# Five output projections and their norms as one block each, tile by tile, with matmuls on constants

### What is the reference?

```python
def _self_output(h, residual, w, b, g, be):
    h = h @ w + b
    h = h + residual
    mu = jnp.mean(h, axis=-1, keepdims=True)
    var = jnp.mean(jnp.square(h - mu), axis=-1, keepdims=True)
    return (h - mu) * jax.lax.rsqrt(var + LN_EPS) * g + be
...
x = x + _L0_attn_ref(_layernorm(x, axis=-1), ...)    # ends in out @ Wout
x = x + _L0_ffn_ref(_layernorm(x, axis=-1), ...)
x = x + _L1_xattn_ref(_layernorm(x, axis=-1), ...)   # ends in out @ w_proj
x = x + _L1_attn_ref(_layernorm(x, axis=-1), ...)    # ends in out @ WO
x = x + _L1_ffn_ref(_layernorm(x, axis=-1), ...)
```

### What was edited?

`project_and_normalize` takes the place of `out_projection` and the `norm_phase` behind it at five places. Each tile of 128 tokens is transposed, projected, added, normalized and transposed back by itself. The bias is added to the residual on GpSimd. A first square root stands at the head of ScalarE's program. TensorE gets matmuls on constants (`stay_busy`, and 16 of them at the head of each remaining norm that ends in transposes). The block that issued the loads of the later weights is gone: those loads are issued in the first such block, and those of layer 1 in `experts0`, behind its own early loads.

```diff
@@ -185,20 +185,18 @@
         "L0_xattn_so_g", "L0_xattn_so_be", "L0_xattn_fo_b", "L0_xattn_fo_g", "L0_xattn_fo_be", "L0_attn_norm_w"]
-def begin_loading(pr, st, names):
-    nc = pr.nc
+def loading_of(pr, st, names):
     loaded = pr.sem(st, "weights_loaded")
     for name in names:
         k, m = pr.inp[name].shape
         pr.w[name] = pr.sb(st, name, [P, k // P, m])
-    with nc.Block() as block:
-        @block.sync
-        def _(sp):
-            for name in names:
-                sp.dma_start(pr.w[name][:, :, :], pr.inp[name].rearrange("(c p) n -> p c n", p=P)).then_inc(loaded, 16)
-    return loaded, 16 * len(names)
+    def issue(sp):
+        for name in names:
+            sp.dma_start(pr.w[name][:, :, :], pr.inp[name].rearrange("(c p) n -> p c n", p=P)).then_inc(loaded, 16)
+    return (loaded, 16 * len(names)), issue
 def wait_for(pr, loading):
@@ -663,6 +661,9 @@
+BUSY_MATMULS = 16
 def norm_phase(pr, src, dst, dstT=None, gain=None, shift=None, add=None, rms=None):
     nc = pr.nc
@@ -738,6 +739,8 @@
             if dstT is not None:
                 @block.tensor
                 def _(pe):
+                    for _ in range(BUSY_MATMULS):
+                        pe.matmul(ps_t[:, 0, :], pr.cb("identb"), pr.constsb[:, 0:N], start=True, stop=True)
                     pe.wait_ge(done, NT)
                     for c in range(C):
                         for t in range(NT):
@@ -833,52 +836,123 @@
                 load_back(NJ - 1)
-def out_projection(pr, src_tile, K, weight, bias, residual, dst):
+def project_and_normalize(pr, src_tile, K, weight, bias, residual, total, gain=None, shift=None, ahead=lambda sp: None):
     nc = pr.nc
+    dst, dstT = pr.xn, pr.xT
     with ExitStack() as st:
-        srcT = pr.sb(st, "srcT", [P, K, N])
-        tmp = pr.sb(st, "tmp", [P, NT, D])
-        ps_t = pr.ps(st, "ps_t", [P, 2, N])
-        ps_o = pr.ps(st, "ps_o", [P, NT, D])
-        turned, copied, made, steps = (pr.sem(st, n) for n in ("turned", "copied", "made", "steps"))
+        srcT = pr.sb(st, "srcT", [P, NT, K * P])
+        added = residual if bias is None else pr.sb(st, "added", [P, NT, D])
+        centred = pr.sb(st, "centred", [P, NT, D])
+        stats = pr.sb(st, "stats", [P, NT, 6])
+        mv = pr.sb(st, "mv", [P, NT, 2])
+        std = pr.sb(st, "std", [P, NT])
+        rstd = pr.sb(st, "rstd", [P, NT])
+        first_root = pr.sb(st, "first_root", [P, 1])
+        ps_t = pr.ps(st, "ps_t", [P, 2, 512])
+        ps_o = pr.ps(st, "ps_o", [P, NT, 512])
+        ps_x = pr.ps(st, "ps_x", [P, 2, C, 2 * P])
+        turned, copied, made, bias_added, steps, var_ready, std_ready, done, x_turned = (pr.sem(st, n) for n in (
+            "turned", "copied", "made", "bias_added", "steps", "var_ready", "std_ready", "done", "x_turned"))
         with nc.Block() as block:
+            @block.sync
+            def _(sp):
+                ahead(sp)
+            @block.gpsimd
+            def _(pool):
+                if bias is not None:
+                    for t in range(NT):
+                        nc.gpsimd.tensor_tensor(added[:, t, :], residual[:, t, :], bias[:, :], ALU.add).then_inc(
+                            bias_added, 1)
             @block.tensor
             def _(pe):
-                for c in range(K):
-                    if c >= 2:
-                        pe.wait_ge(copied, c - 1)
-                    for t in range(NT):
-                        mm = pe.transpose(ps_t[:, c % 2, t * P:(t + 1) * P], src_tile(t, c), pr.cf("ident"))
+                def turn(t):
+                    if t >= 2:
+                        pe.wait_ge(copied, t - 1)
+                    for c in range(K):
+                        mm = pe.transpose(ps_t[:, t % 2, c * P:(c + 1) * P], src_tile(t, c), pr.cf("ident"))
                     mm.then_inc(turned, 1)
-                pe.wait_ge(copied, K)
+                def project(t):
+                    pe.wait_ge(copied, t + 1)
+                    for c in range(K):
+                        mm = pe.matmul(ps_o[:, t, 0:D], srcT[:, t, c * P:(c + 1) * P], weight[:, c, :],
+                                       start=(c == 0), stop=(c == K - 1))
+                    mm.then_inc(made, 1)
+                def stay_busy(bank, n):
+                    for _ in range(n):
+                        pe.matmul(bank, pr.cb("identb"), pr.constsb[:, 0:512], start=True, stop=True)
+                turn(0)
+                turn(1)
+                stay_busy(ps_x[:, 1, :, :].rearrange("p c n -> p (c n)"), 3)
                 for t in range(NT):
-                    for c in range(K):
-                        mm = pe.matmul(ps_o[:, t, :], srcT[:, c, t * P:(t + 1) * P], weight[:, c, :],
-                                       start=(c == 0), stop=(c == K - 1))
-                mm.then_inc(made, 1)
+                    project(t)
+                    if t + 2 < NT:
+                        turn(t + 2)
+                for t in range(NT):
+                    stay_busy(ps_t[:, 0, :], 3)
+                    pe.wait_ge(done, t + 1)
+                    for c in range(C):
+                        mm = pe.transpose(ps_x[:, t // 2, c, (t % 2) * P:(t % 2 + 1) * P], dst[:, t, c * P:(c + 1) * P],
+                                          pr.cf("ident"))
+                    mm.then_inc(x_turned, 1)
             @block.scalar
             def _(act):
-                for c in range(K):
-                    act.wait_ge(turned, c + 1)
-                    nc.scalar.copy(srcT[:, c, :], ps_t[:, c % 2, :]).then_inc(copied, 1)
+                def root(t):
+                    act.wait_ge(var_ready, t + 1)
+                    nc.scalar.activation(std[:, t:t + 1], std[:, t:t + 1], ACT.Sqrt).then_inc(std_ready, 1)
+                def copy_x(pair):
+                    act.wait_ge(x_turned, 2 * pair + 2)
+                    nc.scalar.copy(dstT[:, :, pair * 2 * P:(pair + 1) * 2 * P], ps_x[:, pair, :, :])
+                nc.scalar.activation(first_root[:, :], pr.cf("parity")[:, 0:1], ACT.Sqrt)
+                for t in range(NT):
+                    act.wait_ge(turned, t + 1)
+                    nc.scalar.copy(srcT[:, t, :], ps_t[:, t % 2, 0:K * P]).then_inc(copied, 1)
+                for t in range(NT - 1):
+                    root(t)
+                copy_x(0)
+                root(NT - 1)
+                copy_x(1)
             @block.vector
             def _(dve):
                 v = nc.vector
-                dve.wait_ge(made, 1)
-                if bias is None:
-                    v.tensor_tensor(dst[:, :, :], ps_o[:, :, :], residual[:, :, :], ALU.add)
-                else:
-                    v.tensor_tensor(tmp[:, :, :], ps_o[:, :, :], bc(bias[:, :], 1, NT), ALU.add).then_inc(steps, 1)
-                    dve.wait_ge(steps, 1)
-                    v.tensor_tensor(dst[:, :, :], tmp[:, :, :], residual[:, :, :], ALU.add)
+                link = Chain(dve, steps)
+                def moments(t):
+                    dve.wait_ge(made, t + 1)
+                    if bias is not None:
+                        dve.wait_ge(bias_added, t + 1)
+                    link(v.tensor_tensor(total[:, t, :], ps_o[:, t, 0:D], added[:, t, :], ALU.add))
+                    link(v.bn_stats(stats[:, t, :], total[:, t, :]))
+                    link(v.bn_aggr(mv[:, t, :], stats[:, t, :]))
+                    v.tensor_scalar(std[:, t:t + 1], mv[:, t, 1:2], LN_EPS, None, ALU.add).then_inc(var_ready, 1)
+                def normalize(t):
+                    if gain is not None:
+                        link(v.scalar_tensor_tensor(out=centred[:, t, :], in0=total[:, t, :], scalar=mv[:, t, 0:1],
+                                                    in1=gain[:, :], op0=ALU.subtract, op1=ALU.mult))
+                    dve.wait_ge(std_ready, t + 1)
+                    link(v.reciprocal(rstd[:, t:t + 1], std[:, t:t + 1]))
+                    if gain is not None:
+                        v.scalar_tensor_tensor(out=dst[:, t, :], in0=centred[:, t, :], scalar=rstd[:, t:t + 1],
+                                               in1=shift[:, :], op0=ALU.mult, op1=ALU.add).then_inc(done, 1)
+                    else:
+                        v.tensor_scalar(dst[:, t, :], total[:, t, :], mv[:, t, 0:1], rstd[:, t:t + 1],
+                                        ALU.subtract, ALU.mult).then_inc(done, 1)
+                moments(0)
+                for t in range(1, NT):
+                    moments(t)
+                    normalize(t - 1)
+                normalize(NT - 1)
 def cross_attention(pr, buffers):
@@ -1768,7 +1842,7 @@
     link(v.tensor_tensor(sel, gt, eq, ALU.add))
-def experts0(pr, xn, xT, residual, dst, next_cross):
+def experts0(pr, xn, xT, residual, dst, next_cross, ahead):
     nc, inp = pr.nc, pr.inp
@@ -2470,14 +2545,14 @@
                 cross.open_queries(st)
                 project_context(pr, cross)
                 cross_attention(pr, cross)
-            later_weights = begin_loading(pr, l0, LATER_WEIGHTS)
```

(26 more changed lines are left out.)

### What does the profiler show before the change?

One profiled execution on the slowest core, in us unless ns is written; L12 is line 12 of the kernel. 1 busy time (PEld: TensorE's weight loads), 2 busy tenths in 40 slices (PEclk: granted clock), 3 DMA queues, 4 the chain that ended last, 5 costly groups with the idle time before them and its releaser, 6 DMA issues. The chain is left out here.

```text
span 1895.5 us, 35714 instructions
## 1 busy us (share of the span) xinstructions
PE 1657.8 (87%) x12064; PEld 989.1 (52%) x12064; DVE 1129.2 (60%) x1947; ACT 853.4 (45%) x1734; POOL 180.0 (9%) x271
## 2 busy tenths in 40 slices
PE   7999969999999969658948999359999999978697
PEld 3444425444444436336827888225444544445587
DVE  5677758888888827246440000258888888735211
ACT  2222217777777737213421111017777777735222
POOL 1322210000000000001122000300000000000000
PEclk9999979999999979878967999669999999999699
DMA  5577675444344220000086999534433444130242
GB/s 183 177 214 199 194 154 117 68 67 62 59 61 66 34 100 1 1 1 0 1 213 209 314 311 331 162 53 68 68 61 58 64 66 66 18 91 1 67 134 78
DMA packets 146008, 198.68 MB, mean 105 GB/s; under 512 B 26104, under 2 KB 119136, under 8 KB 139548
## 3 DMA queue, kind: packets, MB, share of 16 engines
q1 hardware_dynamic: 142324, 193.54, 42.4%
q0 software_dynamic: 1536, 2.17, 0.4%
q10 hardware_dynamic: 2064, 1.87, 0.3%
HBM read 159.08 MB, written 43.11 MB: 107 GB/s over the span
## 5 line engine op out<-in xcount | busy, mean ns | idle before, releaser
L1122 DVE TENSOR_REDUCE top<-ps 128x1 f32<-128x1024 f32 x512 | 603.5, 1219 | 83.8 <-PE ps L1012 70.7
L1110 ACT ACTIVATE probs<-ps 128x512 f32<-128x512 f32 x1024 | 558.5, 600 | 204.3 <-PE ps L1033 191.9
L1033 PE MATMUL ps<-qst,kst 105*128 105x256 bf16 x2048 | 354.3, 276 | 7.7 <-DVE qst L1134 2.4
L1012 PE MATMUL ps<-kst,qst 105*128 105x512 bf16 x1024 | 317.1, 393 | 34.8 <-POOL qst L966 28.5
L1033 PEld LDWEIGHTS ps<-qst,kst 105*128 105x128 bf16 x2048 | 170.2, 100 | 228.1 <-ACT probs L1110 85.9
L1047 PE MATMUL ps_o<-probs,vst 128*32 128x256 f32 x4096 | 274.1, 385 | 2.3 <-ACT probs L1110 2.3
L1047 PEld LDWEIGHTS ps_o<-probs,vst 128*32 128x32 f32 x4096 | 106.8, 109 | 113.4 <-issue 51.5
L1012 PEld LDWEIGHTS ps<-kst,qst 105*128 105x128 bf16 x1024 | 90.1, 99 | 102.3 <-issue 59.8
L1962 PE MATMUL ps_h<-xe,wgu 128*128 128x80 f32 x1024 | 126.5, 284 | 3.4 <-ACT xe L2013 1.9
L1962 PEld LDWEIGHTS ps_h<-xe,wgu 128*128 128x128 f32 x1024 | 123.4, 201 | 4.7 <-ACT xe L2013 2.3
L488 PE MATMUL ps_k<-ctxT,wk 128*128 128x512 f32 x256 | 121.7, 598 | 2.6 <-DVE square_weights L653 2.6
(11 more groups left out here) (333 smaller groups left out, 1789.4 us busy)
## 6 DMA issues: line engine op xcount, KB each, us to landing
kst<-kd SPq DMA_DIRECT2D x384, 128.0 KB
kd<-kp SPq DMA_DIRECT2D x64, 384.0 KB, 2.8
wgu<-in_L_ffn_wg_dram SPq DMA_DIRECT2D x32, 512.0 KB, 4.8
wgu<-in_L_ffn_wu_dram SPq DMA_DIRECT2D x32, 512.0 KB, 6.6
wd<-in_L_ffn_wd_dram SPq DMA_DIRECT2D x32, 512.0 KB, 6.7
w<-in_L_ffn_w_dram SPq DMA_DIRECT2D x16, 1024.0 KB, 5.5
ctx_sb<-in_ctx_dram SPq DMA_DIRECT2D x16, 512.0 KB, 6.0
vd<-square_weights SPq DMA_DIRECT2D x16, 512.0 KB, 4.1
```

What stands on the lines that cost most here:

```text
L1012: mm = pe.matmul(ps1[:, slot1(m, u), x * 512:(x + 1) * 512], qst[:, m, qt * P:(qt + 1) * P], kst[:, m, c * W1 + x * 512:c * W1 + (x + 1) * ...
L1033: mm = pe.matmul(ps2[:, SCORES2[u], x, :], kst[:, m, kt * P:(kt + 1) * P], qst[:, m, :], start=True, stop=True)
L1110: nc.scalar.activation(probs[:, u % SLOTS, :, :], ps2[:, SCORES2[u], :, :], ACT.Exp).then_inc(probs_ready, 1)
L1122: v.tensor_reduce(top[:, b, u // NC1, u % NC1:u % NC1 + 1], ps1[:, slot1(m, u), :], AX, ALU.max).then_inc(mx, 1)
```

### How fast was the old version?

| | |
|---|---|
| median of 3 runs | 1901.1 us (1899.52 to 1904.48) |
| the profiled execution | 1897.33 us, span 1895.5 us |
| TensorE matmuls busy | 1657.8 us (87%) |
| VectorE busy | 1129.2 us (60%) |
| ScalarE busy | 853.4 us (45%) |
| the last norm's transposes begin | 1751.89 us |

### What was predicted before the run?

The prediction took TensorE to wait for a serial chain where the change acts. Its terms, 24 + 6 + 5 - 4 - 1 = 30 us, gave 1871 us, with a range of 1859 to 1885 us.

### Did it help?

Faster: a run takes 1.7% less time than it did.

The changed kernel takes 1868.43 us (median of 4 runs, 1864.94 to 1872.63) against 1900.31 us for the kernel before in the same comparison; the ratio is 0.983 with a 95% interval of 0.9804 to 0.9857, so 1.7% less and clear of noise. The profiled execution has a span of 1863.1 us against 1895.5 us, 32.4 us less.

What follows compares the result with a forecast made beforehand.

Steps and rivals of the forecast that it cites:

- 24 us from five joined blocks: At the five projection-and-norm places: two with gain 6.5 us each, two plain 3.5 us each, one behind clamped attention 4 us.
- 6 us from two blocks of issues: Ahead of the first place and behind the clamped attention: removing the blocks that issue weight loads gives 6 us more.
- 5 us by the clock: At the five places: a TensorE that has just worked runs transposes and next first matmuls faster, about 1 us each.
- 4 us in the experts: First experts stage: six weights stand in the queue ahead of its rows, a loss put at 4 us.
- 1 us ahead of layer 1's queries: Short norm ahead of layer 1's queries: the 16 constant matmuls may hold it up by 1 us.
- VectorE would work on a tile while TensorE projects the next: In the new joined blocks: VectorE's work on one tile overlaps TensorE's projection of the next; part of the 24 us.
- Behind the last projection about 2.5 us would be left without gain and 4.5 us with it: Joined blocks' tail: about one tile's chain, some 2.5 us without gain; 4.5 us with it, VectorE needing about 2 us per tile.
- Only two of eight transposes and half of the last copies would stay in the tail: Joined blocks' tail: of eight transposes, 1.97 us in all, only two stay, with half of the last copies.
- 6.5 us at each place with gain, 3.5 us at each plain one of layer 1, 4 us behind the clamped attention: The five joined places: the gain expected at each of two with gain, two plain and one behind clamped attention, 24 us together.
- The strongest way to the other side: Joined blocks gain nothing through dearer small operations and constants; experts start 8 us later: about 1908 us; chance of slower 0.03.

### Why was the prediction right?

The forecast was 1871 us, as 24 us from five joined blocks, 6 us from two blocks of issues, 5 us by the clock, less 4 us in the experts and 1 us ahead of layer 1's queries. The kernel took 1868.43 us, from 1900.31 us. The direction and the size came out, but the sum held partly by luck, because terms missed on both sides.

The main cause of the outcome is that VectorE's addition and norm of one tile run beside TensorE's projection of the next ones. With VectorE made to wait for all four tiles, and nothing else changed, the kernel took 1887.41 us: 19 of the 32 us were gone, and in its profile the five places grew by 18.9 us. At the two places where both executions were granted the full clock until the last projection, VectorE began 3.0 us later and the place took 3.6 and 4.0 us longer. Without this overlap the five places took 89.5 us against 96.7 us in the kernel before, and the two blocks that only issued loads make up 6.8 of these 7.2 us. Leaving out the matmuls on constants cost 10 us (1878.47 us), putting the blocks of issues back 5 us (1873.21 us). The three overlap and were timed in another set of runs, so their sum of 34 us need not be 32.

Step by step:

- *VectorE would work on a tile while TensorE projects the next.* Right, and the main part.
- *Behind the last projection about 2.5 us would be left without gain and 4.5 us with it.* This step failed: 4.4 us and 6.4 us were left. The forecast took one tile's chain for the case without gain, as though TensorE were the slower engine. VectorE needs 1.73 us for a tile there and TensorE about 1.08 us to project one and transpose another, so VectorE is behind by the end. With gain a tile costs VectorE 2.31 us. Only behind the clamped attention, where TensorE needs about 2.17 us a tile, was less left, 3.2 us. Part of the miss came back: at the first place the last projection ended 1.5 us earlier after the first transposes, at a granted clock of 0.76 until then against 0.60 before.
- *Only two of eight transposes and half of the last copies would stay in the tail.* Right: from the last transposes to the next stage's first matmul it takes 1.36 us at the first place, where the eight took 2.89 us (704.02 to 706.91).
- *6.5 us at each place with gain, 3.5 us at each plain one of layer 1, 4 us behind the clamped attention.* Less the waits on issues, the trace gives 6.0 and 5.2 us, 0.2 and 3.8 us, and 4.2 us: 19 us instead of 24. The two plain places together fell 3.1 us short and the two with gain 1.9 us. The wait behind the last projection, about 1.9 us longer than forecast at each, is more than enough for this; part of it was won back ahead of it. The uneven split of the plain ones is the clock's: until the last projection the place with `w_proj` was granted 0.63 where the kernel before had 1.00, and the one with `WO` 1.00 where it had 0.76. Set side by side at 1.00, the old place with `w_proj` (13.90 us) and the new one with `WO` (11.67 us) differ by 2.2 us, not 3.5 us. Whether the change has to do with the clock at `w_proj` is not shown; with constants added to the old kernel alone, its unchanged projection there met 0.62.
- *The two issuing blocks would give 6 us.* The trace gives 6.8 us (TensorE's wait of 4.27 us became 0.76 us; VectorE's wait of 3.63 us ahead of the statistics behind the clamped attention, against 0.30 us at other places, is gone). About right in the trace; with both blocks put back the kernel took 5 us more, net of the experts' rows coming 1.5 us earlier, and that difference is not clear of noise.
- *A TensorE that has just worked would give 5 us.* Probably too small: without the constants the kernel took 10 us more. Its trace places 2.5 us of its loss in the five blocks, 6.3 us in the two self-attentions and the queries right behind, and 3.4 us where no constant stands near. With constants alone, the kernel before gained 7.7 us, none of it in the five places.
- *The experts would start 4 us later behind the weights.* Right in kind, too large: 1.7 us.
- *The constants would hold up the short norm ahead of layer 1's queries by 1 us.* Its transposes did come 0.97 us later after the norm's start (4.91 against 3.94 us), but then took 1.04 us instead of 1.97 us, so that the next stage began 7.42 us after the norm's start against 7.39 us. The eight matmuls of the queries then took 3.67 us instead of 5.05 us.
- Not foreseen: the code ahead of the first place and layer 1's cross-attention, neither of them changed, were 2.4 and 1.0 us shorter in the profiled execution. In the other four runs the code ahead of the first place, unchanged there too, was 1.2 to 2.4 us shorter as well. So this is luck as far as the runs show, and part of what made up for the missing 5 us.

The strongest way to the other side, in which dearer small operations and constants ahead of real work eat up the gain, came true in part only. VectorE's work at `WO`, from its first addition to its last result, did grow from 5.4 to 7.0 us (1746.42 to 1751.84 before, 1712.00 to 1718.97 after), which its start 4.1 us sooner behind the first transposes more than pays for. The constants stood in real waits for the most part; at the plain places they held up the last tile's transposes by some 0.4 us.

The root at the head of ScalarE's program, which the forecast gave no price, moved its table load from beside VectorE's statistics to ahead of the first copy. At `WO` in the kernel before, the load was over at 1749.19, and the root then waited for VectorE until 1750.01:

```profile
1747.91 1.28 ACT L732 ACT_TABLE_LOAD   x1 [6.82 <-PEq L845]
...
1750.01 0.20 ACT L732 ACTIVATE std<-std 128x4 f32<-128x4 f32 x1 [0.81 <-DVE std L689]
```

```profile
1709.02 1.28 ACT L914 ACT_TABLE_LOAD   x1 [1.35 <-PEq L1295]
...
1710.42 0.63 ACT L917 COPY srcT<-ps_t 128x256 f32<-128x256 f32 x2
```

The first copy now begins 1.37 us after the block's first transposes at all five places, where it began 0.67 us after them at `WO` before (1739.35 to 1740.02). No run takes that root out, so its net worth is open. At the first place the load took 1.28 us from 680.44. The Trainium skill, "ScalarE: Activation LUTs", section "What ACT_TABLE_LOAD costs", gives some 1283 ns for the load itself; the trace agrees, with 1.28 us.

### What carries over to other kernels?

When a chain of two engines is cut into tiles, find which engine is slower per tile before counting what is left behind the last one: the wait that remains is that engine's backlog, not one tile's chain. Here two chunks made VectorE the slower one and four chunks TensorE. Keeping TensorE busy in its waits paid more in the next stages than in the blocks themselves here, so it is read there. A single block's time at one granted clock should not be set against its time at another; look for the same code in another run first.

### What was not expected of the hardware?

The granted clock behind the same code differed between executions. Behind the unchanged cross-attention of layer 1, the kernel before was granted 1.00 over the transposes and projections with `w_proj`; with constants added to its norms alone, the same code was granted 0.62, and the projections ended 2.6 us later. At `WO` it was 0.76 before and 1.00 in that run. In the last stage, unchanged as well, 24 matmuls of the first expert took 3.51 us before and 5.01 us after, and the stage was 1.65 us longer.

Rows queued behind weights landed after a varying time. From the issue of the experts' rows to their first use it took 1.90 us before, 1.93 us with the weights in a block of their own again, 2.79 us with the six weights ahead of them, and 6.46 us where VectorE was made to wait and the weights were still being issued 1.4 us before the rows (987.60 to 993.70, rows at 995.09). The Trainium skill, "DMA: Bandwidth & Descriptors", section "Two DMAs through the same engine are not ordered", says that within one queue of one engine descriptors start in order but are pipelined; the later landing behind queued weights agrees with it, and none of these runs tells it from plain sharing of bandwidth.
